# A two-layer graph network: the adjacency laid out turned in memory, loads in larger pieces, a new order of the opening

### What is the reference?

```python
def layer0(h, adj, weight, bias):
    d = adj.sum(axis=1) ** (-0.5)
    adj_norm = d[:, :, None] * adj * d[:, None, :]
    return einsum('bnm,bmo->bno', adj_norm, h @ weight) + bias

def layer1(x, mask, ...):                      # mask is adj
    h = relu(bn1(conv1d(x, conv1_w)))          # 1 tap
    h = bn2(conv1d(h, conv2_w, pad=8))         # 17 taps
    x_conv = relu(h + x)
    s = x @ w_se.T + b_se                      # 3 features
    A = exp(-squared_distances(s)) * mask
    x_nmp = A @ relu(x @ w_msg.T + b_msg)
    return gru(concat(x_conv, x_nmp), x, w_ih, w_hh, b_ih, b_hh)

x = x + layer0(relu(layernorm(x)), adj, ...)
x = x + layer1(relu(layernorm(x)), adj, ...)
```

### What does the change do?

The host lays out x, y and the adjacency so that each partition reads one contiguous piece per load, the adjacency already turned, and packs the small inputs into four arrays (small, front, taps, gates). TensorE's `transpose_adj` is gone; `copy_adj` on ScalarE reads the loaded tile and keeps the degree sums. The opening is put in another order on all engines: on TensorE, aggregation and projection of pair 2 stand earlier, messages, own_conv and distances of the opening are reordered, and some fillers (`keep_busy`) are placed anew. The orders of VectorE, ScalarE and GpSimd are rewritten to match; of these, cut, only the beginning of ScalarE's is shown.

```diff
 # host
-        "in_x": a(x),
-        "in_adj": a(adj),
+        "in_x": tiles(x_in),
+        "in_adj": tiles(np.transpose(a(adj), (0, 2, 1))),
 ...
 # sync engine: loads
             def reload(n, q):
-                sp.wait_ge(adjT_done, 2 * (n - 1))
                 sp.wait_ge(h0_ready, 2 * (n - 1))
 ...
-            sp.dma_start(rows[:], rows_in.unsqueeze(0).broadcast_to([P, 2, P])).then_inc(weights_in[0], 16)
-            sp.dma_start(w0[:], w0_in).then_inc(weights_in[0], 16)
-            sp.dma_start(w_f[:, W1:W1 + P], w1_in).then_inc(weights_in[1], 16)
-            sp.dma_start(wms[:], wms_in).then_inc(weights_in[1], 16)
-            sp.dma_start(taps[:, 1:TAPS + 1, :].rearrange("p k o -> p (k o)"), w2_in).then_inc(weights_in[2], 16)
+            sp.dma_start(taps[:, 1:TAPS + 1, :].rearrange("p k o -> p (k o)"), taps_in).then_inc(taps_loaded, 16)
+            sp.dma_start(front[:], front_in).then_inc(front_loaded, 16)
             reload(2, 0)
 ...
 # TensorE: the opening
-            keep_busy(5)
-            transpose_adj(0, 0)
-            keep_busy(5)
-            pe.wait_ge(adjT_copied, 2)
-            transpose_adj(1, 1, graphs=(0,))
-            pe.wait_ge(adjT_copied, 4)
-            transpose_adj(1, 1, graphs=(1,))
+            keep_busy(12)
             aggregate(0, 0)
-            pe.wait_ge(weights_in[0], 32)
+            pe.wait_ge(small_loaded, 16)
             project(0, ps_out, uT_early)
-            aggregate(1, 1, ps_u1)
+            keep_busy(3)
+            aggregate(1, 1, ps_u1, graphs=(0,))
+            keep_busy(3)
+            aggregate(1, 1, ps_u1, graphs=(1,))
             project(1, ps_out1, uT_early)
-            keep_busy(6)
-            pe.wait_ge(uT_ready, 2)
-            transpose_adj(2, 0, ps_adjT2, graphs=(0,))
             transpose_h(0)
-            keep_busy(3)
-            pe.wait_ge(x1_ready, 2)
-            transpose_adj(2, 0, ps_adjT2, graphs=(1,))
-            pe.wait_ge(weights_in[1], 32)
-            pe.wait_ge(adjT_copied, 2 * TILES)
+            pe.wait_ge(front_loaded, 16)
             message_inputs(0, 0)
-            pe.wait_ge(hT_lo_ready, 1)
-            transpose_h(1)
+            pe.wait_ge(x1_ready, 1)
+            aggregate(2, 2)
             pe.wait_ge(w1_lo_ready, 1)
             pe.wait_ge(consts_ready, 16)
             first_conv(0, 0)
+            pe.wait_ge(hT_lo_ready, 1)
+            transpose_h(1)
+            project(2)
+            keep_busy(6, ps_nmp)
             pe.wait_ge(hT_lo_ready, 2)
             transpose_k(0)
             pe.wait_ge(c1_hi_ready, 1)
             pe.wait_ge(c1_ready, 1)
             first_conv(1, 1)
+            keep_busy(6, ps_nmp)
             pe.wait_ge(msg_b_ready, 1)
             distances(0)
-            pe.wait_ge(x1_ready, 1)
-            aggregate(2, 2, graphs=(0,))
-            transpose_adj(3, 1, ps_adjT3, graphs=(0,))
-            aggregate(2, 2, graphs=(1,))
+            keep_busy(6, ps_nmp)
+            own_conv(1, 0, 20)
+            pe.wait_ge(kR_ready, 2)
+            transpose_h(2)
+            messages(0)
             pe.wait_ge(kern_ready, 2)
             message_inputs(1, 1)
-            project(2)
+            own_conv(1, 20, 40)
+            pe.wait_ge(hT_lo_ready, 3)
+            transpose_k(1)
+            own_conv(1, 40, 60)
+            pe.wait_ge(msg_b_ready, 2)
+            distances(1)
             pe.wait_ge(c1_hi_ready, 2)
             pe.wait_ge(c1_ready, 2)
-            transpose_adj(3, 1, ps_adjT3, graphs=(1,))
-            pe.wait_ge(adjT_copied, 3 * TILES)
-            own_conv(1, 0, 20)
-            pe.wait_ge(adjT_copied, 3 * TILES + 2)
-            messages(0)
-            own_conv(1, 20, 40)
-            pe.wait_ge(kR_ready, 2)
-            transpose_h(2)
-            own_conv(1, 40, 60)
-            pe.wait_ge(hT_lo_ready, 3)
-            transpose_k(1)
-            pe.wait_ge(msg_b_ready, 2)
-            distances(1)
-            pe.wait_ge(adjT_copied, 4 * TILES)
 ...
 # TensorE: a step of the sweep
                     first_conv(h, d)
-                    if exists(h + 1):
-                        pe.wait_ge(adjT_copied, TILES * (h + 2))
                     pe.wait_ge(kern_ready, 2 * h)
 ...
                 conv(30, 46)
-                if exists(h + 2):
-                    pe.wait_ge(kern_ready, 2 * (h + 1))
-                    transpose_adj(h + 2, q)
                 conv(46, SHARED_CONV)
 ...
 # ScalarE
-            def copy_adj(n, d, banks=ps_adjT, graphs=(0, 1)):
+            def copy_adj(n, d, graphs=(0, 1)):
+                q = d % 2
                 for b in graphs:
-                    act.wait_ge(adjT_done, 2 * n + b + 1)
+                    act.wait_ge(adj_loaded[q][b], loads_of(n, q))
 ...
-                        act.activation(adjT[d][:, b, mt, :], banks[b][:, mt * N:(mt + 1) * N], ACT.Copy,
+                        act.activation(adjT[d][:, b, mt, :], ADJ[q][:, b, mt, :], ACT.Copy,
                                        accum_out=powers0[:, 1, t:t + 1]).then_inc(adjT_copied, 1)
 ...
             copy_adj(0, 0)
+            copy_adj(1, 1, graphs=(0,))
             relu_h0(0, 0, graphs=(0,))
-            copy_adj(1, 1, graphs=(0,))
+            copy_adj(1, 1, graphs=(1,))
             relu_h0(0, 0, graphs=(1,))
-            copy_adj(1, 1, graphs=(1,))
             copy_u(0, ps_u, uT_early)
 ...
```

More of the change, by code:

```diff
@@ L49, with build_program @@
 OWN_CONV, OWN_TS, SHARED_CONV = 3 * 2 * (A0 + A1), 3 * 2 * AT, 3 * (2 * AT + S0 + S1 + AT)
[L52 to L56, removed]
+def build_program(nc, x, adj, small_in, front_in, taps_in, gates_in, y):
+    PAIRS, _, TD = x.shape
+    TILES = TD // P
+    N = TILES * P // 2
+    assert N == 2 * P and PAIRS % 2 == 0
     NT = N // P
     COLS = 2 * N
-    FEATS = bse_in.shape[0]
-    MS = P + FEATS
+    MS = front_in.shape[1] - P
+    FEATS = MS - P
     LAG = 2
@@ L120, in build_program @@
         own_z = stretch_b[:].rearrange("p (z f k o) -> p z f k o", z=2, f=2, o=P)
-        w_f = sb("w_f", [P, W2])
+        gates_f = sb("gates_f", [P, W2 - WHH])
+        front = sb("front", [P, P + MS])
+        w1_f, wms = front[:, 0:P], front[:, P:P + MS]
         sum_z = sb("sum_z", [P, S0 + S1, P])
@@ L125, in build_program @@
         w_lo = sb("w_lo", [P, WEND], F32R)
[L126 to L130, removed]
+        small = sb("small", [P, 3 * P + 14 + FEATS])
+        w0, rows = small[:, 0:P], small[:, P:3 * P].rearrange("p (r d) -> p r d", r=2)
+        cols, bse = small[:, 3 * P:3 * P + 14], small[:, 3 * P + 14:]
         bn_scale = sb("bn_scale", [P, 2])
@@ L197, in build_program @@
         OUT = [part_of(stretch_a, 7 + q).rearrange("p (t d) -> p t d", t=TILES) for q in range(2)]
-        weights_in = [sem(f"weights_in{c}") for c in range(5)]
+        small_loaded, front_loaded, taps_loaded, gates_loaded = sem("small_loaded"), sem("front_loaded"), sem("taps_loaded"), sem("gates_loaded")
         pool_prep, dve_prep, ident_ready, consts_ready = sem("pool_prep"), sem("dve_prep"), sem("ident_ready"), sem("consts_ready")
@@ L242, in loads_of @@
             return 8 * (n - q) + 16
-        x_pairs = x.rearrange("(n b) (t p) d -> n p (b t) d", b=2, p=P)
-        y_pairs = y.rearrange("(n b) (t p) d -> n p (b t) d", b=2, p=P)
-        adj_pairs = adj.rearrange("(n b) (t p) m -> n p b t m", b=2, p=P)
+        x_pairs = x.rearrange("n p (t d) -> n p t d", d=P)
+        y_pairs = y.rearrange("n p (t d) -> n p t d", d=P)
+        adj_pairs = adj.rearrange("n p (b m k) -> n p b m k", b=2, m=NT)
         def sweep(eng, step):
@@ L341, in weight @@
                 return w(w_hi, at, width), w(w_lo, at, width)
[L343 to L351, removed]
             def aggregate(n, d, out=ps_u, graphs=(0, 1)):
@@ L368, in project @@
                     c = slice(t * P, (t + 1) * P)
-                    last = pe.matmul(out[:, c], rows_of[:, c], w0[:], start=True, stop=True)
+                    last = pe.matmul(out[:, c], rows_of[:, c], w0, start=True, stop=True)
                 last.then_inc(out_done, 1)
@@ L690, in copy_u, with relu_h @@
                 act.activation(out, source, ACT.Copy).then_inc(uT_ready, 1)
-            def relu_h(n, d):
+            def relu_h(n, d, copies=(0, 1)):
                 act.wait_ge(hT_done, n + 1)
-                act.activation(hT_hi[:, d], ps_hT, ACT.Relu).then_inc(hT_hi_ready, 1)
-                act.activation(hT[:, d], ps_hT, ACT.Relu).then_inc(hT_ready, 1)
+                for part, ready in ((hT_hi, hT_hi_ready), (hT, hT_ready))[copies[0]:copies[-1] + 1]:
+                    act.activation(part[:, d], ps_hT, ACT.Relu).then_inc(ready, 1)
             def update_gate(n):
@@ L766, in _ @@
             copy_adj(0, 0)
+            copy_adj(1, 1, graphs=(0,))
             relu_h0(0, 0, graphs=(0,))
-            copy_adj(1, 1, graphs=(0,))
+            copy_adj(1, 1, graphs=(1,))
             relu_h0(0, 0, graphs=(1,))
-            copy_adj(1, 1, graphs=(1,))
             copy_u(0, ps_u, uT_early)
```

(194 more changed lines are left out.)

25 lines of the change are left out of this document (6 added, 19 removed).

### What does the profiler show before the change?

How to read it: one execution, slowest core, us unless ns; L and a number is a source line. 1 busy time by engine, 2 the same in 40 slices (tenths; PEclk the granted TensorE clock), 3 DMA queues, 4 the chain that set the end, 5 groups by cost and what they waited for, 6 DMA issues and landing times.

```text
span 395.0 us, 7135 instructions
## 1 busy us (share of the span) xinstructions
PE 371.6 (94%) x2366; PEld 336.9 (85%) x2366; DVE 294.2 (74%) x784; ACT 257.1 (65%) x577; POOL 171.0 (43%) x190
## 2 busy tenths in 40 slices
PE   7567979999999999999999999999999999999993
PEld 7354969999898989999898989999898989888972
DVE  5578786769795878779785878679785878466655
ACT  2659686858677676858677676758677666562242
POOL 2667567437062644437062644437162634131000
PEclk9995989999999999999999999999999999999998
DMA  6711102002030303002030303012030101010101
GB/s 209 261 57 44 36 2 80 2 21 87 0 109 0 109 0 104 7 25 83 0 106 0 106 0 103 3 32 74 0 109 0 28 1 29 0 29 0 28 0 53
DMA packets 26939, 19.16 MB, mean 49 GB/s; under 512 B 1440, under 2 KB 26656, under 8 KB 26784
## 3 DMA queue, kind: packets, MB, share of 16 engines
q1 hardware_dynamic: 26096, 18.55, 15.4%
q10 hardware_dynamic: 816, 0.27, 0.3%
HBM read 14.62 MB, written 4.19 MB: 48 GB/s over the span
## 4 chain that ended last, share of the span: by engine, by line
PE 85%; ACT 5%; DVE 4%; POOL 3%; issue 1%; DMA 1%; DVEq 0%; ACTq 0%; POOLq 0%; SPq 0%
PE psum L446 16%; PE psum L418 14%; PE psum L336 9%; PE psum L338 9%; PE psum L337 9%; PE psum L359 7%; PE psum L481 7%; PE psum L369 3%; PE psum L393 3%; PE psum L349 3%; PE psum L471 2%; PE psum L375 2%; PE psum L381 2%; POOL rstd L1279 1%; DMA ADJ<-in_adj 1%
## 5 line engine op out<-in xcount | busy, mean ns | idle before, releaser
L1308 POOL TENSOR_TENSOR c_lo<-c,c_hi 128x512 fp32r<-128x512 f32 x16 | 25.0, 1560 | 104.4 <-DVE k_node L979 99.8
L1038 DVE TENSOR_TENSOR nmp_lo<-psum,nmp_hi 128x512 fp32r<-128x512 f32 x16 | 11.1, 692 | 40.0 <-ACT nmp_hi L758 40.0
L1266 POOL TENSOR_TENSOR roots<-powers,minus_half 128x8 f32<-128x8 f32 x16 | 29.8, 1865 | 22.8 <-ACT adjT L677 19.6
L734 ACT ACTIVATE kL<-psum 32x256 fp32r<-32x256 f32 x32 | 12.0, 376 | 37.2 <-PE psum L461 36.8
L1316 POOL TENSOR_TENSOR sums_lo<-sums,sums_hi 128x650 fp32r<-128x650 f32 x16 | 24.0, 1501 | 26.6 <-ACT sums_hi L708 26.6
L359 PE MATMUL psum<-adjT,h 128*128 128x256 f32 x128 | 31.7, 389 | 3.0 <-ACT h L683 3.0
L683 ACT ACTIVATE h<-X,shift,scale 128x128 f32<-128x128 f32 x64 | 26.6, 485 | 8.9 <-POOL shift L1270 8.9
L336 PE MATMUL psum<-hT_hi,w_hi 128*128 128x512 f32 x64 | 29.8, 466 | 1.5 <-issue 1.5
L481 PE MATMUL psum<-kern,msg 128*128 128x256 f32 x128 | 30.8, 384 | 0.0
L446 PE MATMUL psum<-sums_hi,w_hi 128*128 128x256 f32 x168 | 29.9, 295 | 0.0
L446 PE MATMUL psum<-sums_hi,w_lo 128*128 128x256 f32 x168 | 29.8, 288 | 0.0
(11 more groups left out here) (162 smaller groups left out, 1099.4 us busy)
## 6 DMA issues: line engine op xcount, KB each, us to landing
ADJ<-in_adj SPq DMA_DIRECT2D x32, 256.0 KB, 3.0
X<-in_x SPq DMA_DIRECT2D x15, 256.0 KB, 3.6
out_y<-stretch_a SPq DMA_DIRECT2D x15, 256.0 KB, 2.3
stretch_a<-in_w SPq DMA_DIRECT2D x1, 1088.0 KB, 8.9
w_f<-in_wih SPq DMA_DIRECT2D x1, 384.0 KB, 5.2
X<-in_x ACTq DMA_DIRECT2D x1, 256.0 KB, 4.2
out_y<-stretch_a SPq DMA_DIRECT2D x2, 128.0 KB, 1.8
w_f<-in_whh SPq DMA_DIRECT2D x1, 192.0 KB, 4.3
```

The lines of the kernel that those rows point to most:

```text
L1266: pool.tensor_tensor(roots0[q][:], powers0[:], minus_half[:], ALU.pow).then_inc(roots0_ready, 1)
L1308: pool.tensor_tensor(c1_lo[:, :, 2 * q:2 * q + 2, 2:2 + QPH], c1[q][:, :, C1PAD:C1PAD + N].rearrange("p b (j f) -> p f b j", f=4), c1_hi[: ...
```

### What were the times without the change?

| | before |
|---|---|
| time, median of 3 | 397.78 us |
| the profiled execution's own time | 396.83 us |
| its span in the trace | 395.0 us |
| TensorE (PE) busy | 371.6 us, 94% |
| VectorE (DVE) busy | 294.2 us, 74% |
| ScalarE (ACT) busy | 257.1 us, 65% |
| GpSimd (POOL) busy | 171.0 us, 43% |
| granted clock of TensorE, mean | 0.978 |
| chain that ended last, share of PE | 85% |

### What was expected?

The prediction took TensorE, without idle time from 70 to 310 us, as the pace of the sweep. From 397.8 us it took 9 us for the sweep and 5 us for the opening: 384 us, between 378.5 and 389.

### Did it help?

Faster: a run takes 2.7% less time than it did.

The kernel after takes 387.62 us (median of 4 runs, 386.59 to 387.99), the kernel before on the same chip 398.04 us (397.36 to 399.45): 10.4 us less, a ratio of 0.9728 with a 95% interval of 0.9696 to 0.9759.

What follows compares the result with a forecast made beforehand.

Steps and rivals of the forecast that it cites:

- 9 of the 9.5 us: Sweep: leaving out the transposes of 12 pairs, 0.79 us each, takes 9.5 us from TensorE's queue; 9 counted as gain.
- TensorE doesn't need its result for several us: Sweep: TensorE needs the transposed h's result only several us later, so little of the 9.5 us is given back.
- this handoff could not move up: Sweep: ScalarE waited only 0.19 us for a pair's transposed h, so this handoff can't come 0.79 us earlier.
- 1 us at the head: Opening's head: pair 0's transposes (1.13 us) between the adjacency's landing and the first copy go; 1 us kept.
- 4 us behind: Opening, further on: pair 2's aggregation and projection move ahead into TensorE's gaps; only part is kept, 4 us.
- The way to slower: Opening: taps' load delays message inputs' load, ScalarE and VectorE pace, sweep keeps nothing of 9.5 us; 400 us, slower 0.04.
- ScalarE's copies: Sweep: as many copies, reading SBUF in place of PSUM, 0.61 us against 0.60 us; priced at nothing.

### Why was the prediction right, and where its sum was not?

Forecast were 384 us, 378.5 to 389, against 397.78 us; measured were 387.62 us, nearer to the upper end of the range than to its middle. Direction and range held, and the mechanism in every second step of the sweep: the kernel is faster because TensorE, which had no idle time from 70 to 310 us, no longer turns the adjacency. With the turning left out of the sweep alone and the rest as before, the kernel took 391.23 us in place of 397.18, so that is 6 us and the main cause. The new opening with its layouts, while the transposes stood in the sweep, took 394.42 us: 2.8 us. The forecast had given these parts 9 and 5 us.

**The sweep: 6 us for 9.** The step that failed was the one that counted 9 of the 9.5 us because "TensorE doesn't need its result for several us". The result in question is the transposed h, of which ScalarE makes the high part and VectorE then the low one. That this handoff could not move up was right for odd steps, where the high part starts 13.4 to 14.0 us into the step in both kernels. What was wrong is the claim that TensorE has time to spare behind it. In even steps the claim holds, and they went from 22.35 to 21.54 us, the whole price of eight transposes. In odd steps it doesn't: already in the kernel before, VectorE ended the low part 0.05 to 0.12 us ahead of TensorE's product for the z gate, which waits for it. TensorE was 100% busy and yet had no room. The odd steps took 21.9 us before and after. With the low part made ahead of two additions of 2.2 us on VectorE, all odd steps but one fell to 21.4 us, and the kernel took 386.16 us, 2.0 us less than one with the unchanged sweep measured alongside (388.20): that wait was the cause of most of what was missing.

VectorE could not follow since its chain, which starts from a projection that stands ahead of the transposes in the step, has no gap from there to the low part. Part of this chain is time lost beside GpSimd: operations on 128x8 and 128x4 elements, 0.17 us elsewhere, took 1.25 and 1.33 us while GpSimd ran its operations on 128x512 and 128x650 elements, and ended within 0.02 us of these. This was so in before as well (1.25 and 1.34 us). The Trainium skill, SBUF — State Buffer, section Who interferes with whom, says that the only thing over which the two contend is a pair of ports that they share, that it works as an exclusive lock, and that a VectorE instruction with two SBUF inputs contends with a GpSimd instruction that reads SBUF. The 128x8 operation has two such inputs and ended at 90.06 us, as GpSimd's did at 90.04 us, and so agrees with it. That VectorE's chain would shorten without GpSimd's two operations was not tried.

**The opening: 3 us for 5.** The forecast took 1 us at the head, for the transposes between the adjacency's landing and its first copy, and 4 us behind, for the earlier aggregation and projection of pair 2. The sweep began at 52.91 us and not 55.99, 3.1 us earlier. The head had the wrong sign: the first transposes of h came at 24.26 us and not 22.60, 1.7 us later. So all that was put in another order behind it made up 3.1 + 1.7 = 4.8 us, more than the 4 forecast; pair 2's aggregation went from 37.2 to 28.1 us, but no run shows how much of the 4.8 us is due to it alone.

At the head the transposes did go, and ScalarE's first copy of the adjacency began at 4.41 us and not 5.88. But its third copy waited for the second graph's adjacency until 6.30 us, and the new order puts two copies of pair 1 ahead of pair 0's normalised rows, so these began at 9.95 us, as in before (10.00). TensorE's idle 4.8 us before the first aggregation came on top: the granted clock of the stretch behind them was 0.73, so for part of it TensorE ran at the lower of its two levels, 1.2 and not 2.4 GHz, and eight matmuls of the aggregation took 3.75 us. With fillers in the gap they took 2.19 us at a clock of 1.00, and yet the residual behind them (the sum of layer 0's result and x) began no earlier, and the kernel took 387.39 us. For VectorE's new order puts the statistics of pair 2's x ahead of pair 0's residual, and there it waits 3.73 us for a load. With these two exchanged the first transposes of h came at 21.90 us, the sweep began 2.2 us earlier and the kernel took 385.81 us. The granted clock of its opening was higher too; against runs without the exchange whose clock was nearer to it, 1.4 to 1.9 us remain. The slowest of its four runs, at a mean clock of 0.980 and not 0.989, took 387.83 us.

**The way to slower** that was named, loads that come too late and a sweep in another engine's rhythm, is half there: a load of x, not the taps, held the head, and VectorE's rhythm holds the odd steps. Neither outweighs the gain.

**The larger pieces** got no price in the forecast. With small pieces again the kernel took 388.20 us, so some 0.6 us may be theirs, which is within the scatter of the runs. The Trainium skill, Perfetto Trace Analysis, section DMA Optimizations, calls larger transfers the primary optimization where a kernel is bound by DMA at a high HBM utilization. The sweep here, at a DMA share of 0.13 to 0.15, is not in that case, so no run here shows what it says.

**ScalarE's copies** were priced at nothing and cost a little: 403 ns each from SBUF where they took 369 ns from PSUM. No wait in the sweep was traced to that.

What stays open: 8.8 us are accounted for by the two parts and by the profiled executions, and the medians differ by 10.4 us. The runs of one kernel scatter by 0.3 to 3 us, so the rest can't be assigned.

### What carries over to other kernels?

An engine at 100% may have no slack left: before counting on what is taken out of its queue, look in each kind of step at when the operands of its next waits were ready, since a wait that ends 0.1 us early shows no idle time and takes back all but that 0.1 us. A sweep with steps of two kinds has to be counted for each kind. In an opening, an engine that serves its queue in order must not meet a wait for a load ahead of work whose data is already there: here that was worth 1.4 to 2.2 us, and fillers that keep TensorE busy ahead of it 0.8 us at most.

### What did the runs show that was not expected?

- Tiny operations of VectorE, 0.17 us alone, took 1.14 to 1.45 us beside GpSimd's large operations, two of them in every odd step of both kernels.
- GpSimd suffers likewise: its product for the shift of 128x4 elements took 0.20 to 0.26 us in most steps and 0.89 us in some, where VectorE's masks of 128x512 elements ran; in after the transposes of the normalised rows then came 0.6 us later (12.5 us into the step and not 12.0).
